# First attention of a two-layer kernel: query one head ahead, values three heads behind, softmax shift in the contraction

### What is the reference?

```python
def _L0_attn_ref(x, gamma, w_qkv, w_out):            # x: 8 x 512 x 128, 8 heads of 128
    l2 = jnp.sqrt(jnp.sum(x * x, axis=-1, keepdims=True))
    xn = x / jnp.maximum(l2, 1e-12) * scale_norm * gamma
    qkv = jnp.einsum('bnc,fc->bnf', xn, w_qkv)       # split into q, k, v by head
    ...
    q = q * scale_attn
    sim = jnp.einsum('bihd,bjhd->bhij', q, k)
    sim = jnp.where(causal_mask, neg, sim)
    attn = jax.nn.softmax(sim, axis=-1)
    out = jnp.einsum('bhij,bjhd->bihd', attn, v)
    out = out.reshape(b, n, DIM_INNER)
    return jnp.einsum('bnf,cf->bnc', out, w_out)

xn = _layernorm(x, axis=-1)
s = _L0_attn_ref(xn, L0_attn_gamma, L0_attn_w_qkv, L0_attn_w_out)
g = _silu(_L0_ffn_ref(xn, L0_ffn_w_up, L0_ffn_w_down))
x = x + s * g
xn = _layernorm(x, axis=-1)
s = _L1_attn_ref(xn, ...)                            # 16 heads of 8, relative positions
g = _silu(_L1_ffn_ref(xn, ...))                      # 16 experts, top 2, and a shared one
x = x + s * g
```

### What does the change do?

Gamma is multiplied into the weights on GpSimd instead of into Z, and channel 0 of the weights is subtracted from every channel; channel 0 of Z becomes the constant 128. The rough scores' negated maxima, now bf16, are turned into a row of the value bank by four matmuls with the identity (`turn`), and ScalarE writes that row, divided by 128, over partition 0 of the query's high half. The scores' matmul with it then holds the shift, and the matmul of ones with the diagonal is gone, as is the diagonal. The next head's query is projected between score groups 0 and 1, the value projection stands behind the rough scores, the values matmul is three heads behind, and the query and probability tiles have four buffers instead of two.

```diff
+                pool.wait_ge(g_in, 16)
+                pool.wait_ge(w_in, 32)
+                nc.gpsimd.tensor_tensor(wgam[:, :, :], wqkv[:, :, :], bc_mid(gamma[:, :], 3 * H0),
+                                        ALU.mult).then_inc(wg_step, 1)
+                pool.wait_ge(wg_step, 1)
+                nc.gpsimd.tensor_tensor(wqkv[:, :, :], wgam[:, :, :], bc_last(wgam[:, :, 0], P),
+                                        ALU.subtract).then_inc(wz_ok, 1)
...
+                nc.vector.memset(Z[:, :, :, 0:1], Z0)
...
-                        nc.vector.scalar_tensor_tensor(out=Z[:, c % 2, i], in0=XC[:, k, :], scalar=za[:, k:k + 1],
-                                                       in1=gamma[:, :], op0=ALU.mult, op1=ALU.mult)
+                        nc.vector.tensor_scalar(Z[:, c % 2, i, 1:DIM], XC[:, k, 1:DIM], za[:, k:k + 1], None, ALU.mult)
...
-                pe.wait_ge(w_in, 32)
+                pe.wait_ge(wz_ok, 1)
...
-    NB = 4
+    NB, NQ, NP = 4, 4, 4
+    LATE = 3
...
-        mx = sb("mx0", [P, 2, LT], F32, st)
-        dmx = sb("dmx0", [P, 2, LT, P], BF16, st)
+        mx = sb("mx0", [P, 2, LT], BF16, st)
         PF = sb("PF0", [P, 2, 10 * P], F32, st)
-        PH = sb("PH0", [P, 2, 10 * P], F16, st)
-        PL = sb("PL0", [P, 2, 10 * P], F16, st)
+        PH = sb("PH0", [P, NP, 10 * P], F16, st)
+        PL = sb("PL0", [P, NP, 10 * P], F16, st)
...
-                def diagonal(b, h):
-                    pool.wait_ge(aux_max, (count(b, h) + 1) * LT)
-                    nc.gpsimd.tensor_tensor(dmx[:, h % 2, :, :], bc_mid(ident_bf[:, :], LT),
-                                            bc_last(mx[:, h % 2, :], P), ALU.mult).then_inc(dmx_ready, 1)
-
...
+                def slot(b, h):
+                    if back(b, h, 1):
+                        low(*back(b, h, 1))
+                    if h == LATE - 1 and back(b, h, LATE):
+                        keep(b - 1)
+
...
+                def query_high(b, h):
                     act.wait_ge(q_ready, count(b, h) + 1)
-                    nc.scalar.copy(qH[:, h % 2, :], QP[:, :]).then_inc(q_hi, 1)
+                    nc.scalar.copy(qH[:, h % NQ, :], QP[:, :]).then_inc(q_hi, 1)
+
+                def value_high(b, h):
                     act.wait_ge(v_ready, count(b, h) + 1)
 
                     wait_for(act, o_ready, (count(b, h) - NB + 1) * 2)
                     nc.scalar.copy(VH[:, h % NB, :, 0:P], VPV).then_inc(v_hi, 1)
 
-                def exponentials(b, h):
-                    for k, (o0, o1) in enumerate(GRP):
-                        n = h * NGRP + k
-                        bank = ST[n % 2][:, 0:o1 - o0]
-                        act.wait_ge(st_ready, b * (H0 * NGRP) + n + 1)
-                        nc.scalar.activation(PH[:, h % 2, o0:o1], bank, ACT.Exp, scale=1.0 / QK_SCALE * SM0)
-
-                        wait_for(act, p_low, (count(b, h) - 2) * NGRP + k + 1)
-                        nc.scalar.activation(PF[:, h % 2, o0:o1], bank, ACT.Exp,
-                                             scale=1.0 / QK_SCALE * SM0).then_inc(p_ready, 1)
-
-                def batch(b):
-                    for h in range(H0):
-                        high(b, h)
-                        if back(b, h, 1):
-                            exponentials(*back(b, h, 1))
-
-                batch(0)
-                with act.Fori(1, BATCH) as b:
-                    batch(b)
-                exponentials(BATCH - 1, H0 - 1)
+                def shift_row(b, h):
+
+                    act.wait_ge(turned, count(b, h) + 1)
+                    nc.scalar.mul(qH[0:1, h % NQ, :], VP[0:1, :], 1.0 / Z0).then_inc(row_ok, 1)
+
...
+                def slot(b, h):
+                    last = back(b, h, 1)
+                    if last:
+                        shift_row(*last)
+                    value_high(b, h)
+                    if last:
+                        exponentials(*last, 0)
+                    if ahead(b, h):
+                        query_high(*ahead(b, h))
+                    if last:
+                        exponentials(*last, 1)
+                        exponentials(*last, 2)
+
...
+                def slot(b, h):
+                    maxima(b, h, 0)
+                    maxima(b, h, 1)
+                    if back(b, h, LATE):
+                        accumulate(*back(b, h, LATE))
+                    maxima(b, h, 2)
+                    value_low(b, h)
+                    if ahead(b, h):
+                        query_low(*ahead(b, h))
+
+                query_low(0, 0)
...
-                def scores(b, h):
-                    pe.wait_ge(q_lo, count(b, h) + 1)
-                    pe.wait_ge(dmx_ready, count(b, h) + 1)
-                    for k, tiles in enumerate(KEYS):
-                        n = h * NGRP + k
-                        wait_for(pe, p_ready, b * (H0 * NGRP) + n - 1)
-                        for r in tiles:
-                            o = slice(r * P, SEQ)
-                            c = BASE[r] - GRP[k][0]
-                            bank = ST[n % 2][:, c:c + SEQ - r * P]
-                            nc.tensor.matmul(bank, z(ZH, b, r * P, P), qH[:, h % 2, o], start=True, stop=False)
-                            nc.tensor.matmul(bank, z(ZL, b, r * P, P), qH[:, h % 2, o], start=False, stop=False)
-                            nc.tensor.matmul(bank, z(ZH, b, r * P, P), qL[:, h % 2, o], start=False, stop=False)
-                            nc.tensor.matmul(bank[:, 0:P], ident_bf[:, :], cmask[:, 1, :], start=False, stop=False)
-
-                            mm = nc.tensor.matmul(bank, ones_bf[:, :], flat(dmx[:, h % 2, r:LT, :]),
-                                                  start=False, stop=True)
-                        mm.then_inc(st_ready, 1)
+                def turn(b, h):
+
+                    pe.wait_ge(aux_max, (count(b, h) + 1) * LT)
+                    pe.wait_ge(v_lo, count(b, h) + 1)
+                    for t in range(LT):
+                        mm = nc.tensor.matmul(VP[0:1, t * P:(t + 1) * P], mx[:, h % 2, t:t + 1], ident_bf[:, :],
+                                              start=True, stop=True)
+                    mm.then_inc(turned, 1)
+
+                def scores(b, h, k):
+                    if k == 0:
+                        pe.wait_ge(q_lo, count(b, h) + 1)
+                        pe.wait_ge(row_ok, count(b, h) + 1)
+                    n = h * NGRP + k
+                    wait_for(pe, p_ready, b * (H0 * NGRP) + n - 1)
+                    for r in KEYS[k]:
+                        o = slice(r * P, SEQ)
+                        c = BASE[r] - GRP[k][0]
+                        bank = ST[n % 2][:, c:c + SEQ - r * P]
+                        nc.tensor.matmul(bank, z(ZH, b, r * P, P), qH[:, h % NQ, o], start=True, stop=False)
+                        nc.tensor.matmul(bank[:, 0:P], ident_bf[:, :], cmask[:, 1, :], start=False, stop=False)
+                        nc.tensor.matmul(bank, z(ZL, b, r * P, P), qH[:, h % NQ, o], start=False, stop=False)
+                        mm = nc.tensor.matmul(bank, z(ZH, b, r * P, P), qL[:, h % NQ, o], start=False, stop=True)
+                    mm.then_inc(st_ready, 1)
...
-                def batch(b):
-                    for h in range(H0):
-                        query(b, h)
-                        project(b, h)
-                        pe.wait_ge(q_hi, count(b, h) + 1)
-                        aux(b, h, 0)
-                        aux(b, h, 1)
-                        if back(b, h, 2):
-                            values(*back(b, h, 2))
-                        aux(b, h, 2)
-                        if back(b, h, 1):
-                            scores(*back(b, h, 1))
-
...
+                def slot(b, h):
+                    last = back(b, h, 1)
+                    if last:
+                        turn(*last)
+                    pe.wait_ge(q_hi, count(b, h) + 1)
+                    aux(b, h, 0)
+                    aux(b, h, 1)
+                    if back(b, h, LATE):
+                        values(*back(b, h, LATE))
+                    aux(b, h, 2)
+                    project(b, h)
+                    if last:
+                        scores(*last, 0)
+                    if ahead(b, h):
+                        query(*ahead(b, h))
+                    if last:
+                        scores(*last, 1)
+                        scores(*last, 2)
+
+                query(0, 0)
+                all_slots(pe, slot)
+                turn(BATCH - 1, H0 - 1)
+                values(BATCH - 1, H0 - 3)
+                for k in range(NGRP):
+                    scores(BATCH - 1, H0 - 1, k)
                 values(BATCH - 1, H0 - 2)
-                scores(BATCH - 1, H0 - 1)
                 values(BATCH - 1, H0 - 1)
```

More of the change, by code:

```diff
@@ L39 @@
 SM1 = float(D1) ** -0.5
+Z0 = 128.0
 NEG = -1.0e30
@@ L178, in l0_prepare @@
         wqkv = sb("wqkv", [P, 3 * H0, P], F32, st)
+        wgam = sb("wgam", [P, 3 * H0, P], F32, st)
         woT = sb("woT", [P, H0, P], F32, st)
```

(114 more changed lines are left out.)

### What did one profiled run look like?

One profiled execution on the slowest core, in us unless ns is written; L12 is line 12 of the kernel. 1 busy time (PEld: TensorE's weight loads), 2 busy tenths in 40 slices (PEclk: granted clock), 3 DMA queues, 4 the chain that ended last, 5 costly groups with the idle time before them and its releaser, 6 DMA issues. The chain is left out here.

```text
span 1971.7 us, 80604 instructions
## 1 busy us (share of the span) xinstructions
PE 1641.8 (83%) x34082; PEld 1342.7 (68%) x34082; DVE 1537.5 (78%) x2818; ACT 1238.8 (63%) x2411; POOL 1257.4 (64%) x994
## 2 busy tenths in 40 slices
PE   1699999999865424989899998999989999948996
PEld 1466666666634213989899898998989989834553
DVE  7766666666678848899999999999899998554555
ACT  1355445544545423979789787887978878814444
POOL 0155555555556412887878887887878878816943
PEclk8799999999977667999999999999999999968998
DMA  3000000000000492011101111010111000040001
GB/s 101 1 2 1 0 0 0 0 0 0 0 1 1 148 315 61 9 31 31 30 8 28 31 31 31 21 30 18 28 30 32 20 18 12 4 135 1 1 1 43
DMA packets 119577, 61.99 MB, mean 31 GB/s; under 512 B 58720, under 2 KB 116576, under 8 KB 119296
## 3 DMA queue, kind: packets, MB, share of 16 engines
q1 hardware_dynamic: 118064, 55.28, 10.2%
q0 software_dynamic: 672, 2.10, 0.3%
q10 hardware_dynamic: 560, 0.26, 0.1%
HBM read 32.06 MB, written 25.56 MB: 29 GB/s over the span
## 5 line engine op out<-in xcount | busy, mean ns | idle before, releaser
L1213 POOL TENSOR_TENSOR PL<-PF,PH 128x512 f16<-128x512 f32 x512 | 659.7, 1306 | 194.5 <-ACT PF L1339 194.1
L1337 ACT ACTIVATE PH<-B 128x512 f16<-128x512 f32 x512 | 305.7, 597 | 115.3 <-PE B L1283 115.1
L1358 DVE TENSOR_TENSOR S1L<-A,S1H 128x512 f16<-128x512 f32 x512 | 331.2, 678 | 46.1 <-ACT S1H L1329 46.0
L1329 ACT CAST S1H<-A 128x512 f16<-128x512 f32 x512 | 302.2, 590 | 88.5 <-PE A L1259 87.9
L1278 PEld LDWEIGHTS B<-qd,toep_bwd 128*128 128x128 f16 x8192 | 280.5, 96 | 63.0 <-issue 3.3
L1283 PE MATMUL B<-idh,S1L 128*128 128x64 f16 x4096 | 310.6, 194 | 0.0
L1283 PE MATMUL B<-idh,S1H 128*128 128x64 f16 x4096 | 310.0, 193 | 0.0
L1339 ACT ACTIVATE PF<-B 128x512 f32<-128x512 f32 x512 | 303.0, 592 | 0.7
L1365 DVE TENSOR_REDUCE mq<-S1H 128x16 f32<-128x2048 f16 x128 | 290.7, 2271 | 0.0
L1278 PE MATMUL B<-qd,toep_bwd 128*128 128x32 f16 x8192 | 285.6, 177 | 0.0
L1253 PE MATMUL A<-kbd,qst 128*128 128x128 f16 x2048 | 203.6, 223 | 92.0 <-DVE kd L1422 36.2
(11 more groups left out here) (265 smaller groups left out, 4378.8 us busy)
## 6 DMA issues: line engine op xcount, KB each, us to landing
q_stack<-hs SPq DMA_DIRECT2D x16, 256.0 KB, 3.5
q_groups<-hx SPq DMA_DIRECT2D x16, 256.0 KB, 3.3
k_stack<-hs SPq DMA_DIRECT2D x16, 256.0 KB, 3.3
k_groups<-hx SPq DMA_DIRECT2D x16, 256.0 KB, 3.3
S<-k_groups SPq DMA_DIRECT2D x32, 128.0 KB, 2.6
qst<-q_stack SPq DMA_DIRECT2D x16, 256.0 KB, 3.4
kbd<-k_stack SPq DMA_DIRECT2D x64, 64.0 KB, 2.0
S<-q_groups SPq DMA_DIRECT2D x32, 128.0 KB, 2.9
```

The source lines that it names most:

```text
L1213: nc.gpsimd.tensor_tensor(PL[:, g, r, :, o], PF[:, j % NP32], PH[:, g, r, :, o], ALU.subtract).then_inc(pl_ok, 1)
L1329: nc.scalar.copy(S1H[:, t % 2, :, i * KC:(i + 1) * KC], A[i % NA][:, :].rearrange("p (h c) -> p h c", h=H1)).then_inc(s1_hi, 1)
L1337: nc.scalar.activation(PH[:, g, r, :, half * QC:(half + 1) * QC], bank, ACT.Exp, scale=SM1)
L1358: nc.vector.tensor_tensor(S1L[:, t % 2, :, o], A[i % NA][:, :].rearrange("p (h c) -> p h c", h=H1), S1H[:, t % 2, :, o], ALU.subtract).the ...
```

### How long did it take before?

| what | value |
|---|---|
| median of 3 runs | 1979.45 us |
| span of the profiled execution | 1971.7 us (its own time, of the slowest core) |
| TensorE (PE) busy | 1641.8 us, 83% |
| VectorE (DVE) busy | 1537.5 us, 78% |
| ScalarE (ACT) busy | 1238.8 us, 63% |
| GpSimd (POOL) busy | 1257.4 us, 64% |

### What did the forecast say?

TensorE was taken to bound the first attention. Per slot 0.42 + 0.16 + 0.55 - 0.22 = 0.91 us, less 0.08 for hops, 0.83 us; over 63 slots 52 us, giving 1927 us, range 1906 to 1950.

### Faster or slower?

Faster: a run takes 3.8% less time than it did.

The changed kernel takes 1899.6 us (median of 4 runs, 1896.26 to 1901.74) against 1975.62 us of the kernel before beside it (1965.75 to 1980.77): ratio 0.9621, interval 0.9591 to 0.965.

What follows compares the result with a forecast made beforehand.

Steps and rivals of the forecast that it cites:

- the wait for the query's cast: TensorE idle before the bound's matmuls in each slot; projecting the query a slot early was to take all 0.42 us.
- the wait for the score bank: TensorE idle 0.26 us before the last score group, for the exponential freeing its bank; 0.16 us a slot to be gained.
- The reserve for the bank wait: 0.10 us a slot of waiting before the last score group, kept because the value cast now precedes the exponentials.
- the ones matmul: Shift matmuls in the scores, 1280 columns a head; their removal was to save TensorE 0.55 us a slot.
- the four turning matmuls: TensorE's new matmuls that turn the maxima into a row; they were to cost 0.22 us a slot.
- hops: Semaphore hops of the new chain; 0.08 us a slot was taken off the gain for them.
- The length of a slot: First attention before the change: 27 head slots from 110 to 300 us, 7.04 us each, TensorE busy 6.38.
- GpSimd's diagonal: GpSimd's work for the old shift; GpSimd was to lose its 1.04 us.
- a new bound: ScalarE gains a row of 512, about 0.59 us, reaching 4.1 us of a 6.2 us slot: no new bound.
- The forecast's slower side: The row's long chain on in-order engines could make TensorE wait 1.2 us a slot: 1998 us; chance of slower 0.03.
- The preparation: Before the attention: GpSimd's two weight passes end long before TensorE wants them; shorter Z operation may save 1 to 2 us.
- the price of GpSimd's traffic: In the preparation, GpSimd's traffic may cost as much as the 1 to 2 us the shorter Z operation may save.

### Why was the prediction right in its direction and short in its size?

**The main cause.** The first attention is bound by TensorE, and TensorE stood still twice in nearly each of its 64 slots, waiting for ScalarE. Projecting the next head's query between two score groups and the values behind the rough scores takes both stops away. With the old shift and its matmul kept and only the order of the work changed, a slot takes 6.19 us against 7.21 us with the old order and the same buffers and distance, and the kernel takes 1911.5 us against 1971.06. That is 1.02 of the 1.22 us that a slot lost, about 60 of 76 us. In the old order the two stops of such a slot measure 0.42 and 0.58 us, 1.00 us together. The order was taken apart only for the query's place; what the value projection's new place brings by itself, no run shows.

**The waits: the mechanism held, the size failed.** The forecast took the wait for the query's cast at 0.42 us and the wait for the score bank at 0.26, the idle times of the rows, and kept 0.10 us of the second. It expected 0.58 us from both; they brought 1.02. The step that failed is this reading of the idle time before a matmul as the time lost. The rows draw a matmul of 128 columns as 0.22 us long, while the next one starts 0.055 us after it. So when the stream stops, 0.16 us of each stop is shown as busy. In the kernel before, the last value matmul starts at 306.36 and its columns end 0.055 us later, and the rough scores start at 307.00: 0.58 us. The last matmul of the score group ahead starts at 303.58 with 384 columns (0.16 us), and the next group starts at 304.17: 0.43 us. The matmuls ahead of the two stops, in the kernel before:

```profile
303.58 0.33 PE L539 MATMUL STP<-dmx,ones_bf 128*128 128x384 bf16 x1
...
306.30 0.22 PE L508 MATMUL VP<-NL,ZH 128*128 128x128 f16 x1
...
306.36 0.22 PE L508 MATMUL VP<-NH,ZL 128*128 128x128 f16 x1
```

A run shows that the longer reading is what a wait costs: with the query in front of the score groups instead of between them, the wait for the bank came back with 0.42 us of idle time in its row, 0.59 us from columns to start, and a slot 0.59 us longer.

The Trainium skill bears on this. Its page "Perfetto Trace Analysis" (section "Tensor Engine Instruction (MATMUL, LD_WEIGHTS)") says that the end of a TensorE instruction in a profile is computed and not observed. "TensorE: Matmul & The Clock Gate" (section "Step-by-step: what each phase is for") says that the drain of one matmul overlaps the next, with 55.6 ns between matmuls of 128 columns, and the trace agrees (55 to 57 ns). By these pages a stop of TensorE begins where the columns end and not where the row's drawn end lies, and the stops measured here are longer than their rows' idle time by just that stretch.

**The reserve for the bank wait was not needed.** The forecast feared that the value's cast, now ahead of the exponentials, would keep 0.10 us of the wait. The last score group starts 0.16 us after a matmul of 384 columns, so there is no stop. The value's cast runs from 302.32 to 302.91, in the time of score group 0, and the exponentials that free the bank are over at 303.73, 0.11 us before TensorE comes at 303.84.

**The shift in the contraction: the sign was right, the value small.** The ones matmul was priced at 0.55 us a head, the four turning matmuls at 0.22 and hops at 0.08, which leaves 0.25 us. Put back on a tile of zeros, the ones matmul cost 0.54 us a slot (6.61 against 6.07 us; the kernel took 1937.68 us). But the shift as a whole gained only 0.12 us a slot (6.19 against 6.07), and 4.8 us from the first cast of the query to the last; the profiled spans of the two kernels are 7 us apart and their medians, which are of different comparisons, 12. The term that was mis-sized is the hops: TensorE stops 0.09 us before the turn and 0.10 us after it, 0.19 us and not 0.08, and 0.54 less 0.22 less 0.19 is 0.13. What makes these two stops, no run shows.

**The length of a slot.** The forecast read 7.04 us a slot from 108 GpSimd operations in 190 us, four a slot. Three of the 108 are copies that come once a sequence, and from cast to cast of the query a slot lasted 7.29 us. TensorE was so busy 6.6 us of a slot and stood 0.68, where the forecast had 6.38 and 0.66. The sum of the gains does not use this length; the slot of 6.2 us against which ScalarE was weighed does.

**GpSimd's diagonal.** That it left the engine brought nothing: with the diagonal in place and the new order TensorE was busy 190.00 of 190 us. Nor is ScalarE a new bound, as forecast: it is busy 126.12 of 190 us, which is about 4.0 us a slot of 6.07, and 1280 columns of dead matmul a head, 0.55 us by their spacing, lengthened the slot by 0.54 us, so it was TensorE that bound it.

**Three heads of distance.** The forecast said nothing of what the third head does. With the old order and the old shift it gains, together with the buffers, 0.08 us a slot and the kernel stays at 1971.06 us. In the new order it is needed: with the values two heads behind TensorE waited 1.67 us for GpSimd's low parts in every slot, and the kernel took 2009.18 us, slower than before. The forecast's slower side, a chain on which TensorE waits more than it gains, so exists in this order, though by GpSimd and the values and not by the row.

**The preparation went the other way.** Forecast were 1 to 2 us either way; the first query comes 4.0 us later. VectorE's new operation for Z is shorter (283 against 346 ns, 32 times), which is 2.0 us, but VectorE lost 4.9 us in one place: eight operations that took 2.14 us took 7.04, as the first of them lasted 5.17 us, until GpSimd's second pass over the weights was over. It also waited 3.4 us and not 2.3 for ScalarE's high half of the tokens. The passes did end long before TensorE wanted the weights (30.98 against 72.58 us), as forecast; the price of GpSimd's traffic was the mis-sized term.

**The sum.** The forecast had 0.83 us a slot. The waits brought 0.44 us more than forecast, the distance 0.08, and the shift 0.13 less: 1.22 us. From the first cast of the query to the last it is 456.9 us before, 449.5 with distance and buffers alone, 386.6 with the new order too, and 381.8 in the changed kernel: 7.4, 62.9 and 4.8 us, 75.1 in all. Less 4.0 us of preparation and with 0.6 gained behind the last cast, that is the 71.7 us between the profiled spans.

It is 75.1 us and not 63 times 1.22, 77 us, since the first three steps gained 1.7 us together and not 3.7. Seven steps of the changed kernel last 6.30 us, one for each later sequence, as the turn waits there for the values' low half; steps of 7.44 and 7.37 us in the kernel before make up for them. In the comparison for the shift alone nothing does, so it brought 4.8 us and not 63 times 0.12. From 80 to 90 us the granted clock was 0.66 in the changed kernel, in part the level of 1.2 GHz and not 2.4, and 1.00 in the kernel before. The first step took 5.24 us in the changed kernel, and with the dead matmuls (granted clock 0.68); it was 3.66 us in the kernel before, with the query in front of the score groups, and with the old order, all three at 1.00. TensorE had been busy 0.9 of the 10 us from 60 to 70 in the changed kernel, but as little with the query in front of the score groups; so what sets the clock there is open.

### What carries over to other kernels?

Price a stop of TensorE from the end of the columns of its last matmul to the start of the next one: the idle time of the row was 0.16 us too short at every wait here, and the two stops of 0.09 and 0.10 us beside the turn did not show in it at all. When one engine waits for another twice in a pipeline slot, first look for work of the next head that can be put where the wait is; the removal of a whole matmul, 1280 columns a head, and GpSimd's diagonal with it, was worth 0.12 us beside 1.02 from the order, as its replacement had matmuls and two stops of its own. Here, moving work forward used up distance elsewhere (1.67 us a slot with two heads), so change the order and the depth together and ask who is last after the move.

### What the hardware did that was not expected

VectorE stood until GpSimd's second pass over the weights was over. Before, eight operations that write XC (TENSOR_SCALAR, 128x128 f32, both sides in SBUF) took 2.14 us; this is VectorE in order of time:

```profile
25.64 2.14 DVE L115 TENSOR_SCALAR XC<-X,mv,rstd 128x128 f32<-128x128 f32 x8
```

In the changed kernel the same eight took 7.04 us, and here are VectorE's row and GpSimd's two passes:

```profile
25.89 7.04 DVE L116 TENSOR_SCALAR XC<-X,mv,rstd 128x128 f32<-128x128 f32 x8
```

```profile
18.89 6.71 POOL L214 TENSOR_TENSOR wgam<-wqkv,gamma 128x3072 f32<-128x3072 f32 x1 [14.35 <-DMA woT<-in_w_outT]
25.67 5.31 POOL L217 TENSOR_TENSOR wqkv<-wgam 128x3072 f32<-128x3072 f32 x1
```

All operations of this line that write XC, by the group's shortest, median and longest:

```profile
L116 DVE TENSOR_SCALAR XC<-X,mv,rstd x32: 332/340/5168, 9.8 to 61.6; 128x128 f32<-128x128 f32 x32
```

One of the 32 took 5.17 us, the others about the median of 0.34. It is the first of the eight at 25.89, 0.22 us after GpSimd's second pass had begun, and it ended at about 31.06, with the pass (30.98). So one operation of VectorE ended with a pass of GpSimd that had started first. The five other kernels measured with the changed preparation have such a longest operation too, of 4.99 to 5.18 us. In one of them, the one with the query in front of the score groups, it started 0.21 us later (26.10) and took 4.99 us, and ended at 31.09, again with the pass (31.01). The Trainium skill, "SBUF — State Buffer", section "Who interferes with whom", states that VectorE and GpSimd share a port pair in an exclusive lock, that tensor_scalar may enter a mode that takes it, and that whoever issues first has it for the whole instruction. The trace agrees. That it was this lock and not another cause was not tried in a run, nor whether the passes at another time would give the 4.0 us back.
